# O of the next graph moved between V and the scores, in T's PSUM banks, with w0 at another address

## The edit

In the turns of all but the last two graphs, O of the next graph is done between V and the scores instead of between the scores and attention. O's results go to T's banks 0 and 1 (O of the first graph stays in banks 2 and 3), and the scores to banks 4 to 7, the same as the outputs of attention. The waits follow the banks: T waits for the residual step that read O; the scores of blocks 2 and 3 wait for the reads of V; attention of queries 2 and 3 waits for the last exponential. In all turns attention does its first half in this order: keys 0 and 1 for queries 0 and 1, then for queries 2 and 3; then come keys 2 and 3, for queries 0 and 1 together, for query 2 and for query 3. In SBUF w0's two halves move behind the identity with 192 bytes per partition ahead of them and 320 behind.

```diff
@@ -53,14 +54,16 @@
         x_abs = sbuf("x_abs", [P, BLOCKS, FEATURES])
         wv_h = sbuf("wv_h", [P, CHUNKS, BANK], f32r)
         wv_l = sbuf("wv_l", [P, CHUNKS, BANK], f32r)
-        w0_h = sbuf("w0_h", [P, CHUNKS, FEATURES], f32r)
-        w0_l = sbuf("w0_l", [P, CHUNKS, FEATURES], f32r)
         wqk_h = sbuf("wqk_h", [P, CHUNKS, FEATURES], f32r)
         wqk_l = sbuf("wqk_l", [P, CHUNKS, FEATURES], f32r)
         w0_f = sbuf("w0_f", [P, CHUNKS, FEATURES])
         wk_f = sbuf("wk_f", [P, CHUNKS, FEATURES])
         warm = sbuf("warm", [P, HALF], f32r)
         ident = sbuf("ident", [P, P])
+        apart = sbuf("apart", [P, 48])
+        w0_h = sbuf("w0_h", [P, CHUNKS, FEATURES], f32r)
+        w0_l = sbuf("w0_l", [P, CHUNKS, FEATURES], f32r)
+        apart_rest = sbuf("apart_rest", [P, 80])
 
         v_h = sbuf("v_h", [P, BLOCKS, VCOLS], f32r)
         v_l = sbuf("v_l", [P, BLOCKS, VCOLS], f32r)
@@ -92,8 +95,7 @@
         psum = ctx.enter_context(nc.psum_tensor("psum", [P, 8, BANK], f32))
         Y_BANK = [4, 5]
         V_BANK = [6, 7, 2, 3]
-        S_BANK = [4, 5, 0, 1]
-        O_BANK = [2, 3]
+        S_BANK = [4, 5, 6, 7]
         Q_BANK = [4, 5, 6, 7]
         X1T_BANK = [2, 3]
         T_BANK = [0, 1]
@@ -155,6 +157,10 @@
 
         def is_last(m):
             return m == GRAPHS - 1
+
+        def o_bank(m):
+
+            return X1T_BANK if is_first(m) else T_BANK
 
         def y_bank(m):
 
@@ -272,7 +278,7 @@
 
                 if is_last(m):
 
-                    reach(pe, exp_out, m - 1, 4, 4)
+                    reach(pe, r_out, m, 2, 2)
                 else:
 
                     reach(pe, u_out, m - 1, 4, 2)
@@ -294,9 +300,6 @@
                 reach(pe, u_out, m - 1, 4, 4)
                 for k in range(BLOCKS):
                     rows = slice(k * P, (k + 1) * P)
-                    if k == 2 and is_last(m + 1):
-
-                        reach(pe, r_out, m + 1, 2, 2)
                     for n, (st, mv, c) in enumerate(low_last(x1t_h, x1t_l, wv_h, wv_l)):
                         last = nc.tensor.matmul(psum[:, V_BANK[k], 0:VCOLS], st[:, c, rows], mv[:, c, 0:VCOLS],
                                                 start=(n == 0), stop=(n == 3 * CHUNKS - 1))
@@ -307,9 +310,10 @@
                 reach(pe, yh_out, m, 2, 2)
                 reach(pe, yl_out, m, 2, 2)
                 for k in range(BLOCKS):
-                    if k == 2 and exists(m + 1):
-
-                        reach(pe, tl_out, m + 1, 2, 2)
+                    if k == 2:
+
+                        reach(pe, vl_out, m, 2, 1)
+                        reach(pe, c_out, m, 1, 1)
                     rows = slice(k * P, (k + 1) * P)
                     for n, (st, mv, c) in enumerate(low_last(y_h, y_l, x1t_h, x1t_l)):
                         last = nc.tensor.matmul(psum[:, S_BANK[k], :], st[:, c, rows], mv[:, c, :],
@@ -341,8 +345,9 @@
                         pe.wait_ge(x1l_out, 1)
                     else:
                         reach(pe, xl_out, m, 1, -1)
-
-                    reach(pe, exp_out, m - 2, 4, 4)
+                    if m > 1:
+
+                        reach(pe, r_out, m - 1, 2, 2)
                 for k in range(BLOCKS):
                     if f == 0:
                         reach(pe, adjh_out, m, 4, k + 1)
@@ -357,17 +362,11 @@
                 for f in range(CHUNKS):
                     reach(pe, th_out, m, 2, f + 1)
                     reach(pe, tl_out, m, 2, f + 1)
-                if is_last(m):
-
-                    reach(pe, x1tl_out, m - 1, 2, 2)
-                else:
-
-                    reach(pe, vl_out, m - 1, 2, 2)
                 for half in range(2):
                     for k in range(2):
                         rows = slice((2 * half + k) * P, (2 * half + k + 1) * P)
                         for n, (st, mv, c) in enumerate(low_last(t_h, t_l, w0_h, w0_l)):
-                            last = nc.tensor.matmul(psum[:, O_BANK[half], k * FEATURES:(k + 1) * FEATURES],
+                            last = nc.tensor.matmul(psum[:, o_bank(m)[half], k * FEATURES:(k + 1) * FEATURES],
                                                     st[:, c, rows], mv[:, c, :],
                                                     start=(n == 0), stop=(n == 3 * CHUNKS - 1))
                     last.then_inc(o_mm, 1)
@@ -377,6 +376,8 @@
                     reach(pe, vh_out, m, 2, 2)
                     reach(pe, vl_out, m, 2, 2)
                     reach(pe, exp_out, m, 4, 2)
+                if queries == (2, 3):
+                    reach(pe, exp_out, m, 4, 4)
                 for k in keys:
                     if queries[0] == 0:
                         reach(pe, wgth_out, m, 4, k + 1)
@@ -389,9 +390,8 @@
                             last.then_inc(q_mm, 1)
 
             def make_x1t(m, half):
-                if is_last(m):
-
-                    reach(pe, vl_out, m - 1, 2, 2)
+
+                reach(pe, vl_out, m - 1, 2, 2)
                 reach(pe, x1_out, m, 2, half + 1)
                 for c in range(CHUNKS):
                     for k in (2 * half, 2 * half + 1):
@@ -427,7 +427,6 @@
                     if is_last(m + 1):
                         make_o(m + 1)
                     make_v(m)
-                    make_scores(m)
                 if exists(m + 1) and not is_last(m + 1):
                     if is_first(m + 1):
 
@@ -435,17 +434,17 @@
                         pe.wait_ge(w0h_out, 1)
                         pe.wait_ge(w0l_out, 1)
                     make_o(m + 1)
-                if is_last(m + 1):
-                    make_x1t(m + 1, 0)
-                    make_x1t(m + 1, 1)
-                if is_last(m) or is_last(m + 1):
-                    make_attention(m, range(BLOCKS), (0, 1))
+                if exists(m):
+                    make_scores(m)
+                    if is_last(m + 1):
+                        make_x1t(m + 1, 0)
+                        make_x1t(m + 1, 1)
+
+                    make_attention(m, (0, 1), (0, 1))
+                    make_attention(m, (2, 3), (0, 1))
                     make_attention(m, (0, 1), (2, 3))
                     make_attention(m, (2,), (2, 3))
                     make_attention(m, (3,), (2, 3))
-                elif exists(m):
-                    for q in range(BLOCKS):
-                        make_attention(m, (q,))
                 if is_first(m + 2):
                     make_first_t()
                 elif exists(m + 2):
@@ -642,7 +641,7 @@
                     blocks = slice(2 * half, 2 * half + 2)
                     reach(dve, o_mm, m, 2, half + 1)
                     nc.vector.scalar_tensor_tensor(r[:, blocks, :].rearrange("p k f -> p (k f)"),
-                                                   psum[:, O_BANK[half], :], 0.0,
+                                                   psum[:, o_bank(m)[half], :], 0.0,
                                                    xin[:, (m) % 2, blocks, :].rearrange("p k f -> p (k f)"),
                                                    ALU.max, ALU.add).then_inc(r_out, 1)
                     reach(dve, r_out, m, 2, half + 1)
```

## What the kernel has to compute

```python
# x: 16 x 512 x 256, adj: 16 x 512 x 512, all float32
def _L0_gnn_ref(x, a, kernel):
    t = jnp.einsum('bnm,bmf->bnf', a, x)
    out = jax.nn.relu(jnp.einsum('bnf,fd->bnd', t, kernel))
    mask = (jnp.sum((x != 0).astype(jnp.float32), axis=-1, keepdims=True) > 0).astype(jnp.float32)
    return out * mask

def _L1_gnn_ref(x, adj, Wq_w, Wq_b, Wk_w, Wk_b, Wv_w, Wv_b):
    query = jnp.einsum('bnd,od->bno', x, Wq_w) + Wq_b
    keyt = jnp.einsum('bnd,od->bno', x, Wk_w) + Wk_b
    value = jnp.einsum('bnd,od->bno', x, Wv_w) + Wv_b
    weight = adj * jnp.exp(jnp.einsum('bqd,bkd->bqk', query, keyt))
    weight = weight / jnp.sum(weight, axis=2, keepdims=True)
    return jnp.einsum('bqk,bkd->bqd', weight, value)

x = _layernorm(x + _L0_gnn_ref(x, adj, kernel), axis=-1)
x = _layernorm(x + _L1_gnn_ref(x, adj, ...), axis=-1)
```

## Where the time went without the edit

| what | value |
|---|---|
| time, median of 3 runs | 437.22 us (437.19 to 437.29) |
| time of the profiled execution | 437.73 us |
| its span | 435.8 us |
| mean granted clock of TensorE in it | 0.996 of full speed |
| PE (TensorE matmul) busy | 426.2 us, 98% |
| DVE (VectorE) busy | 346.2 us, 79% |
| ACT (ScalarE) busy | 280.0 us, 64% |
| POOL (GpSimd) busy | 192.9 us, 44% |
| chain that ended last | PE 95% |
| exponential of a score block, ACT L560 | 683 ns mean |
| product with adj, DVE L748 | 690 ns mean |
| high part, ACT L554 | 627 ns mean |
| low part, DVE L742 | 688 ns mean |

### One profiled run, no edit

The page is one execution under the profiler, slowest core; times in us unless marked ns, Lnnn a source line. Parts: engine busy times, 40 slices in busy tenths (PEclk is TensorE's granted clock), DMA queues, the critical chain, the costliest instruction groups (busy, mean ns, idle before and its releaser), DMA issues.

```text
span 435.8 us, 7502 instructions
## 1 busy us (share of the span) xinstructions
PE 426.2 (98%) x2669; PEld 385.3 (88%) x2669; DVE 346.2 (79%) x919; ACT 280.0 (64%) x565; POOL 192.9 (44%) x159
## 2 busy tenths in 40 slices
PE   7999999999999999999999999999999999999993
PEld 7889899898998989899898988989899898988993
DVE  3778698796968869698796969879698796969785
ACT  5585575767757586675767757586675767743662
POOL 3163364625536263454625436363454625432031
PEclk9999999999999999999999999999999999999998
DMA  7713106023060410406023060411505033010102
GB/s 244 273 50 99 48 2 184 11 67 127 2 193 2 119 76 32 162 0 193 3 68 127 0 195 2 143 52 48 147 0 194 0 76 119 2 50 0 51 0 96
DMA packets 15732, 35.47 MB, mean 81 GB/s; under 512 B 1744, under 2 KB 3024, under 8 KB 15696
## 3 DMA queue, kind: packets, MB, share of 16 engines
q1 hardware_dynamic: 15120, 34.48, 24.5%
q10 hardware_dynamic: 576, 0.52, 0.4%
HBM read 26.61 MB, written 8.39 MB: 80 GB/s over the span
## 4 chain that ended last, share of the span: by engine, by line
PE 95%; DVE 1%; DMA 1%; issue 1%; ACT 0%; DVEq 0%; POOLq 0%; POOL 0%; SPq 0%
PE psum L386 21%; PE psum L322 20%; PE psum L315 20%; PE psum L301 10%; PE psum L370 10%; PE psum L266 7%; PE psum L400 3%; PE psum L270 3%; DMA adj<-in_adj_t 1%; PE psum L247 0%; DVE y_l L716 0%; DVE r L644 0%; DVE stats L621 0%; DVE u L615 0%; PE psum L256 0%
## 5 line engine op out<-in xcount | busy, mean ns | idle before, releaser
L807 POOL TENSOR_TENSOR adj_l<-adj,adj_h 128x512 fp32r<-128x512 f32 x56 | 72.1, 1299 | 117.6 <-ACT adj_h L481 117.6
L386 PE MATMUL psum<-v_h,wgt_h 128*128 128x258 f32 x256 | 72.4, 283 | 0.0
L386 PE MATMUL psum<-v_l,wgt_h 128*128 128x258 f32 x256 | 72.3, 282 | 0.0
L386 PE MATMUL psum<-v_h,wgt_l 128*128 128x258 f32 x256 | 72.2, 282 | 0.0
L837 POOL TENSOR_TENSOR x1b<-x,bv 128x1024 f32<-128x1024 f32 x16 | 38.2, 2386 | 52.4 <-DVE u L615 51.2
L602 DVE TENSOR_TENSOR t_l<-psum,t_h 128x512 fp32r<-128x512 f32 x32 | 22.0, 690 | 46.9 <-ACT t_h L485 46.9
L560 ACT ACTIVATE wgt<-psum,c_key 128x512 f32<-128x512 f32 x64 | 43.7, 683 | 23.5 <-PE psum L315 23.3
L322 PE MATMUL psum<-adj_h,x_h 128*128 128x512 f32 x128 | 51.2, 400 | 0.1
L554 ACT ACTIVATE wgt_h<-wgt 128x512 fp32r<-128x512 f32 x64 | 40.2, 627 | 16.3 <-DVE wgt L748 16.3
L322 PE MATMUL psum<-adj_h,x_l 128*128 128x512 f32 x128 | 50.1, 391 | 0.0
L315 PE MATMUL psum<-x1t_l,y_h 128*128 128x512 f32 x128 | 50.0, 391 | 0.0
(11 more groups left out here) (89 smaller groups left out, 1132.3 us busy)
## 6 DMA issues: line engine op xcount, KB each, us to landing
adj<-in_adj_t SPq DMA_DIRECT2D x64, 256.0 KB, 5.3
xin<-in_x SPq DMA_DIRECT2D x15, 512.0 KB, 6.0
out<-yout SPq DMA_DIRECT2D x15, 512.0 KB, 2.9
xin<-in_x ACTq DMA_DIRECT2D x4, 128.0 KB, 5.9
wq_f<-in_wq_bq SPq DMA_DIRECT2D x1, 258.0 KB, 5.2
w_f<-in_w SPq DMA_DIRECT2D x1, 256.0 KB, 3.9
wk_f<-in_wk SPq DMA_DIRECT2D x1, 256.0 KB, 4.1
wv_f<-in_wv_t SPq DMA_DIRECT2D x1, 256.0 KB, 5.8
```

The source lines that it names most:

```text
L386: last = nc.tensor.matmul(psum[:, Q_BANK[q], 0:VCOLS], st[:, k, q * P:(q + 1) * P], mv[:, k, :], start=(k == 0 and n == 0), stop=(k == BLO ...
L807: nc.gpsimd.tensor_tensor(adj_l[:, k, :], adj[:, m % RING, k, :], as32(adj_h[:, k, :]), ALU.subtract).then_inc(adjl_out, 1)
```

## A guess before measuring

The prediction took TensorE's matmuls, end to end, to bound the kernel. It summed 437.2 plus 0 to 1.4 us for key 1, less what the layout may give, to 437.5 us, 8 in 10 between 434.6 and 440.6.

## Measured

Change in run time: +0.85%.

The kernel with the change takes 440.92 us (median of 6 runs, 440.85 to 442.71) against 437.25 us before (6 runs): ratio 1.0085, 95% interval 1.0065 to 1.0104. It is slower by 3.67 us.

A forecast was written before the change was run, and what follows sets the result against it.

The forecast's parts named there:

- TensorE bounds the kernel, and only a new wait can cost: Steady turns: TensorE's matmuls run end to end, period about 26.1 us; the change removes and adds none, but can add waits.
- Only key 1 is tight, 0 to 0.1 us a turn, 14 turns: Attention: key 1's low part ready at about 223.2 us, wanted at 223.17; cost 0 to 0.1 us a turn, 14 turns.
- Keys 0, 2 and 3 come in time: Attention: low parts ready at 221.8, 224.5 and 225.2 us, wanted at 222.45, 225.3 and 226.05.
- The residual step and the transposes just meet: After attention: r read out by 227.8 us, before T at 228.21; x1 by 230.9, just met by transposes near 231.
- No row shows that matmuls run faster at w0's new address: TensorE's matmuls: a gain only if they run faster in other banks or at w0's other addresses, which no row shows.
- what the layout may give: Possible gain from the layout, taken off 437.2 plus 0 to 1.4 us without a figure of its own.
- The sum: Whole kernel: 437.2 plus 0 to 1.4 us, less what the layout may give, giving 437.5 us.
- The way to slower that the prediction named: Key 1 and the transposes each 0.1 to 0.15 us late every turn: 14 x 0.25 = 3.5 us, giving 440.7 us.

## Afterwards

### Why the prediction was right or wrong

The cause of the outcome is a wait inside attention. With O of the next graph moved ahead of the scores, nothing stands between the scores and attention, and TensorE gets to the second key block before its weights' low part is there. It resumed behind the sixth matmul 0.41 us after it had started the one before, where 0.12 us is usual, and attention took 6.09 us instead of 5.76. That is 0.33 us in each of 15 graphs, 5.0 us (14 of them with O moved ahead, and the last by the order of attention alone, since no O stands there in either kernel), of which the rest of the change gives some 1.3 back; the kernel went from 437.25 to 440.92 us. With the low part of key 1 made 0.56 us sooner, by another order of the same work on ScalarE and VectorE, attention took 5.73 us and the kernel 437.06 us. With O put back alone it took 436.40 us. So the wait is shown as the cause, and the new banks and the order by keys don't slow attention by themselves. But the order sets when key 1 is wanted: behind six matmuls here, behind twelve in the last turn of the kernel before, which had no break with the low part just as late (0.69 us behind the end of the scores in both).

- **TensorE bounds the kernel, and only a new wait can cost.** Right. Matmul for matmul the work is the same, and all of the loss is one break a turn. The Trainium skill, "Perfetto Trace Analysis", section "Identifying the Most-Contended Engine", says that TensorE's matmul busy share is not a good measure of how near a kernel is to the most that the engine could do. No run here shows how near that is; the share was 98% before and 97% after.
- **Only key 1 is tight, 0 to 0.1 us a turn, 14 turns.** The place was right and the size was wrong; this is the step that failed. The runs showed 0.33 us a turn, in 15 turns. The prediction put the low part of key 1 9.09 us after the end of V (223.2 - 214.11) and TensorE's wish for it 9.06 us after it (223.17 - 214.11), so 0.03 us late. The low part came after 224.59 - 215.64 = 8.95 us, a little early. But its weight load was due at 224.34, 8.70 us after V, 0.36 us sooner than the wish. Of that, 0.16 us is the start of attention, read from the chain, which counts it from the end of the last matmul of the stage before (222.45), while its first matmul ran from 222.29 already in the kernel before. Another 0.11 us is the load, which goes ahead of its matmul (224.34 and 224.45), and 0.08 us is that O and the scores together took 8.26 us and not 8.34. The load then started 0.12 us after the low part ended, at 224.71, a step that the prediction had at zero. That is 0.37 us late: 0.25 from the low part itself, 0.12 from VectorE's end to the load. The load ahead also showed in the kernel before, whose loads each start 0.1 to 0.2 us before their matmul. The Trainium skill, "TensorE: Matmul & The Clock Gate", section "Architectural detail: the array is 16× 32×32, not 1× 128×128", says that TensorE can pull weight loads ahead of matmuls in flight. The trace agrees, with loads 0.11 to 0.12 us ahead of their matmuls in attention; by that rule a wait on the weights would bind at the load.
- **Keys 0, 2 and 3 come in time.** Right: no second break in attention.
- **The residual step and the transposes just meet.** Right: r ended at 229.25, 0.47 us before T's first weight load, and x1 was ready at 232.36, 0.21 us before the first transpose, and there was no break in either place. The wait of T for r was covered. When the break in attention was taken away, T's first half took 0.1 us more in each turn, with its first load 0.18 to 0.19 us behind the end of r in three of them; that this wait is the cause is read from those rows, and no run leaves it out.
- **No row shows that matmuls run faster at w0's new address.** The sum took off "what the layout may give" without a figure of its own, and it gave a little: O took 2.83 instead of 2.87 us, the scores 5.44 instead of 5.47. With w0 at its old address and the rest of the change kept, O took 2.88 us and the kernel 442.36 us, 1.4 us more.
- **Not foreseen:** in the turn before the last, V no longer waits for the residual step of the last graph, which saved 0.51 us once.
- **The sum.** 437.2 plus 0 to 1.4 was forecast. With 0.33 us in 15 places, less 0.07 us a turn and 0.5 once, it would have been 437.25 + 5.0 - 1.0 - 0.5 = 440.75. The way to slower that the prediction named, key 1 and the transposes late by 0.25 us a turn and 440.7 us, came near the outcome in size by chance: all of it was key 1, about three times as late as priced there, and none was the transposes.

Open is why the address matters, and for which of the moved tensors. Two ways out on TensorE's side were not run. One is the old order of the last turns, key 0 for all four queries first. With the new banks, queries 2 and 3 have to wait for the last exponential, which ended at 224.63 (223.94 + 0.69), 0.29 us behind 224.34, so by these rows a wait of about the same size would stay. The other is to wait for key 1's low part only ahead of the matmul that reads it, two matmuls later; as an estimate from the same rows its load would be due at 224.58 and come at 224.71, 0.13 us late instead of 0.37.

### What to carry to other kernels

When every slot of the bounding engine is full, the order of its work decides how much slack each of its inputs has. Before moving a filler away from between a producer's start and its consumer, count the time from the consumer's weight load and not from its matmul, take its start from the timeline and not from the chain, and add the step from the producer's end to that load. Here a deadline that seemed missed by 0.03 us was missed by 0.37 us in each steady turn; another, the transposes, which also seemed just met, held. So where a count comes within a few tenths of a microsecond, price both outcomes, and multiply by all the turns, the last one too. If an operand comes late by a little, look first at the order on the engines that make it: doing both parts of key 1 ahead of the exponential and the product of key 2 took the whole break away without touching TensorE.

### What the runs showed of the hardware

- A break cost what the weight load was late, and not what the matmul was late: attention with the break took 6.09 us and without it 5.73, 0.36 us more. The held load was 0.37 us late and its matmul 0.29 us, since it started 0.03 us behind the load instead of 0.11. The next matmul then came 0.20 us later, where 0.12 us is usual.
- A weight load that waited for VectorE started 0.12 us after the end of VectorE's operation in attention, in a steady turn and in the last. At the start of T, with the low parts made sooner, it was 0.18 to 0.19 us in three turns.
- 24 matmuls of 256 columns took 2.83 us with w0 moved, and its neighbours in SBUF with it, and 2.86 to 2.88 us with all at the old addresses, in either place in the turn and in either pair of banks. The cause is not known.
- Where attention went query by query, TensorE waited through most of 2.97 us with nine matmuls in it; in six of 14 turns the 39 matmuls after it ran at a granted clock of 0.73 or 0.74 of full speed, a mean between the two levels of 2.4 and 1.2 GHz, and took 6.41 to 6.46 us instead of 4.93. The waits were the same in the turns that kept the full clock.
